# A seventh small table looked up by matmul, and the order of TensorE's work within a tile, in a recommender kernel (CIN and MLP)

### What is the reference?

```python
e = stack([tbl_f[ids[:, f]] for f in range(26)], axis=1)      # 2048 x 26 x 32
x1 = einsum('bik,bjk,hij->bhk', e, e, W1) + b1                # 128 features
x2 = einsum('bik,bjk,hij->bhk', x1, e, W2) + b2               # 128 features
z = sum(concatenate([x1, x2], axis=1), axis=-1)               # 2048 x 256
h = concatenate([z, dense_ctx], axis=1)                       # + 16
h = maximum(h @ W_top1 + b_top1, 0)                           # 512
h = maximum(h @ W_top2 + b_top2, 0)                           # 256
y = h @ W_top3
```

### Which lines change?

Table 22 (1,250 rows) moves from the gathers to the lookups: 19 gathers and 7 looked-up tables for a tile; the second lookup group has two tables, and a PSUM bank of its own. The second kind of triple products puts eight steps into one bank: a round is four first steps, four first steps, and eight second steps, and there is one second bank instead of two. All of a tile's triple products follow each other; lookups, cross sums and MLP results come behind them, and five MLP results lie between field sums. `top2` loses its own SBUF space and is loaded later into the space of `sums`; the last MLP product has 33 output partitions (32 of them unused) instead of 1; `folded` and `gram_ready` become one semaphore for each of the two tile positions. The diff, cut to its core:

```diff
 HALF = STEPS // 2
 HALVES = 2 * TILES_PER_BLOCK
 BANK_STEPS = 4
-BANKS_PER_HALF = HALF // BANK_STEPS
-BANKS_PER_TILE = 2 * BANKS_PER_HALF
-BANKS_PER_BLOCK = TILES_PER_BLOCK * BANKS_PER_TILE
+ROUND_STEPS = 2 * BANK_STEPS
+ROUNDS_PER_HALF = HALF // ROUND_STEPS
+ROUNDS_PER_TILE = 2 * ROUNDS_PER_HALF
+DONE = 3
+DONE_PER_TILE = DONE * ROUNDS_PER_TILE
+DONE_PER_BLOCK = TILES_PER_BLOCK * DONE_PER_TILE
...
-TABLES8, TABLES10 = (9, 12, 16, 17, 23), (25,)
+TABLES8, TABLES10 = (9, 12, 16, 17, 23), (22, 25)
...
+LAST_STRIP = STRIP // 2 + 1
...
-        top2 = sb("top2", [P, TOP1 // P, TOP2])
-        vecs = sb("vecs", [P, VECTORS])
+        at = WORDS8 + WORDS10
+        top2 = sums_flat[:, at:at + TOP1 // P * TOP2].rearrange("p (m n) -> p m n", n=TOP2)
+        vecs = sb("vecs", [P, VECTORS + LAST_STRIP])
...
-        acc_second = [ctx.enter_context(nc.psum_tensor(f"acc_second{i}", [P, 512], F32)) for i in range(2)]
+        acc_second = ctx.enter_context(nc.psum_tensor("acc_second", [P, 512], F32))
         acc_z = ctx.enter_context(nc.psum_tensor("acc_z", [P, 512], F32))
-        acc_look = ctx.enter_context(nc.psum_tensor("acc_look", [P, 512], F32))
+        acc_look = [ctx.enter_context(nc.psum_tensor(f"acc_look{i}", [P, 512], F32)) for i in range(2)]
         acc_mlp = [ctx.enter_context(nc.psum_tensor(f"acc_mlp{i}", [P, 512], F32)) for i in range(2)]
-        ring = [acc_z, acc_look] + acc_mlp
+        ring = [acc_z, acc_look[0]] + acc_mlp
...
-        SUMS_AFTER = 1
         FIRST_RESULTS = 4
-        EARLY_AFTER = {1: 4, 3: 5, 5: 6}
-        MIDDLE_AFTER, MIDDLE_RESULTS = 4, (0, 1)
-        LAST_RESULTS = (2, 3)
-        SUMS_BY = ((0, 9, 4), (9, 18, 5), (18, FIELDS, 6))
-        EARLY_LOOK8, EARLY_LOOK10 = 6, 2
-        IDS_AFTER = 3
+        EARLY_AFTER = {0: 4, 1: 5, 2: 6}
+        RESULTS_AT_ONCE = 2
+        SUMS_BY = ((0, 6, 2), (6, 11, 3), (11, 16, 4), (16, 21, 5), (21, FIELDS, 6))
+        EARLY_LOOK8 = 1
+        IDS_AFTER = 2
         ONEHOTS = PER8 + PER10
         RES1, RES2 = TOP1 // P, TOP2 // P
         RESULTS = RES1 + RES2 + 1
-        SMALL_LOADS = 3
+        SMALL_LOADS = 2
...
+                if t == 0:
+                    sp.wait_ge(wide_ready, 2)
+                    sp.wait_ge(wide_own, OWN_COPIES)
+                    sp.dma_start(top2, w_top2.rearrange("(m p) n -> p m n", p=P)).then_inc(top2_loaded, 16)
...
-                if look and not late_look:
-                    add_parts(i, q, 1, (q + 1) % 2, 0)
                 for h in range(2):
                     if look and h == 1:
-                        add_parts(i, q, 1, (q + 1) % 2, int(not late_look))
+                        for group in range(2):
+                            add_parts(i, q, 1, (q + 1) % 2, group)
                     x = raw[:, HALF * h:HALF * (h + 1), :]
...
-            def triple_banks(i, n):
-                half, s = divmod(n, BANKS_PER_HALF)
+            def triple_round(i, m):
+                half, s = divmod(m, ROUNDS_PER_HALF)
                 if s == 0:
                     pe.wait_ge(half_ready, i * (HALVES * HALF_STEPS) + HALF_STEPS * (half + 1))
-                wait_for(pe, triples_copied, i * (2 * BANKS_PER_BLOCK) + 2 * (n - 1) - 1)
-                for x in range(BANK_STEPS):
-                    t = BANK_STEPS * s + x
-                    for lo, hi in ((0, STRIP), (STRIP, FIRST)):
-                        ins = nc.tensor.matmul(
-                            acc_first[n % 2][lo:hi, FIELDS1 * G * x:FIELDS1 * G * (x + 1)],
-                            pairs[half % 2][:, t, lo:hi],
-                            diag[half % 2][:, t, :, :].rearrange("p j g -> p (j g)"), start=True, stop=True)
-                ins.then_inc(triples_done, 1)
-                wait_for(pe, triples_copied, i * (2 * BANKS_PER_BLOCK) + 2 * (n - 1))
-                for x in range(BANK_STEPS):
-                    t = BANK_STEPS * s + x
+                for b in range(2):
+                    wait_for(pe, triples_copied, i * DONE_PER_BLOCK + (DONE * (m - 1) + b + 1))
+                    for x in range(BANK_STEPS):
+                        t = ROUND_STEPS * s + BANK_STEPS * b + x
+                        for lo, hi in ((0, STRIP), (STRIP, FIRST)):
+                            ins = nc.tensor.matmul(
+                                acc_first[b][lo:hi, FIELDS1 * G * x:FIELDS1 * G * (x + 1)],
+                                pairs[half % 2][:, t, lo:hi],
+                                diag[half % 2][:, t, :, :].rearrange("p j g -> p (j g)"), start=True, stop=True)
+                    ins.then_inc(triples_done, 1)
+                wait_for(pe, triples_copied, i * DONE_PER_BLOCK + DONE * m)
+                for x in range(ROUND_STEPS):
+                    t = ROUND_STEPS * s + x
                     for lo, hi in ((0, STRIP), (STRIP, PADDED - FIRST)):
                         ins = nc.tensor.matmul(
-                            acc_second[n % 2][lo:hi, KEPT * G * x:KEPT * G * (x + 1)],
+                            acc_second[lo:hi, KEPT * G * x:KEPT * G * (x + 1)],
...
-                        ins = nc.tensor.matmul(acc[0:1, cols], top3[:, k:k + 1], hid2[:, k, cols],
+                        ins = nc.tensor.matmul(acc[0:LAST_STRIP, cols],
+                                               vecs[:, VEC_TOP3 + k:VEC_TOP3 + k + LAST_STRIP], hid2[:, k, cols],
                                                start=(k == 0), stop=(k == RES2 - 1))
                 ins.then_inc(mlp_done, 1)
             def tile(i, q, look=True):
-                for n in range(BANKS_PER_TILE):
-                    triple_banks(i, BANKS_PER_TILE * q + n)
-                    if n == SUMS_AFTER:
-                        sum_cross(i, q - 1)
-                        if look:
-                            look_up(i, q, 2, 0)
-                        sum_pairs(i, q - 1)
-                    if n == MIDDLE_AFTER:
-                        for r in MIDDLE_RESULTS:
-                            mlp_result(i, q - 1, r)
-                for r in LAST_RESULTS:
-                    mlp_result(i, q - 1, r)
+                for m in range(ROUNDS_PER_TILE):
+                    triple_round(i, ROUNDS_PER_TILE * q + m)
+                if look:
+                    look_up(i, q, 2, 0)
+                sum_cross(i, q - 1)
+                sum_pairs(i, q - 1)
                 if look:
                     look_up(i, q, 2, 1)
+                for r in range(RESULTS_AT_ONCE):
+                    mlp_result(i, q - 1, r)
                 for lo, hi, r in SUMS_BY:
                     sum_triples(i, q, lo, hi)
                     mlp_result(i, q - 1, r)
...
-                for n in range(BANKS_PER_TILE):
-                    triple_banks(0, BANKS_PER_TILE + n)
-                    if n == EARLY_LOOK10:
-                        look_up(0, 2, 0, 1)
-                    if n in EARLY_AFTER:
-                        mlp_result(0, 0, EARLY_AFTER[n])
-                    if n == EARLY_LOOK8:
+                for m in range(ROUNDS_PER_TILE):
+                    triple_round(0, ROUNDS_PER_TILE + m)
+                    if m == EARLY_LOOK8:
                         look_up(0, 3, 0, 0)
+                    if m == min(EARLY_AFTER):
+                        pe.wait_ge(top2_loaded, 16)
+                    if m in EARLY_AFTER:
+                        mlp_result(0, 0, EARLY_AFTER[m])
...
-            def copy_triples(i, n):
-                q, first = divmod(n, BANKS_PER_TILE)
+            def copy_triples(i, m):
+                q, first = divmod(m, ROUNDS_PER_TILE)
                 if first == 0:
                     wait_for(act, z_done, through(i, q, 2, -2))
-                act.wait_ge(triples_done, i * (2 * BANKS_PER_BLOCK) + (2 * n + 1))
-                tokens = slice(BANK_STEPS * G * n, BANK_STEPS * G * (n + 1))
+                from_token = ROUND_STEPS * G * m
+                for b in range(2):
+                    act.wait_ge(triples_done, i * DONE_PER_BLOCK + (DONE * m + b + 1))
+                    at = from_token + BANK_STEPS * G * b
+                    nc.scalar.copy(
+                        trip1[0:FIRST, :, at:at + BANK_STEPS * G].rearrange("p j (t g) -> p t j g", g=G),
+                        acc_first[b][0:FIRST, 0:BANK_STEPS * FIELDS1 * G].rearrange(
+                            "p (t j g) -> p t j g", j=FIELDS1, g=G)).then_inc(triples_copied, 1)
+                act.wait_ge(triples_done, i * DONE_PER_BLOCK + DONE * (m + 1))
                 nc.scalar.copy(
-                    trip1[0:FIRST, :, tokens].rearrange("p j (t g) -> p t j g", g=G),
-                    acc_first[n % 2][0:FIRST, 0:BANK_STEPS * FIELDS1 * G].rearrange(
-                        "p (t j g) -> p t j g", j=FIELDS1, g=G)).then_inc(triples_copied, 1)
-                act.wait_ge(triples_done, i * (2 * BANKS_PER_BLOCK) + (2 * n + 2))
-                nc.scalar.copy(
-                    trip2[0:SECOND, :, tokens].rearrange("p j (t g) -> p t j g", g=G),
```

(104 more changed lines are left out.)

### Where does the old version spend its time?

How to read it: one execution, slowest core, us unless ns; L and a number is a source line. 1 busy time by engine, 2 the same in 40 slices (tenths; PEclk the granted TensorE clock), 3 DMA queues, 4 the chain that set the end, 5 groups by cost and what they waited for, 6 DMA issues and landing times.

```text
span 480.9 us, 16953 instructions
## 1 busy us (share of the span) xinstructions
PE 441.2 (92%) x6768; PEld 411.9 (86%) x6768; DVE 376.2 (78%) x1325; ACT 190.0 (40%) x521; POOL 334.6 (70%) x328
## 2 busy tenths in 40 slices
PE   2993778898999999999999999999999999998996
PEld 1553777897999999999999999989899999997895
DVE  6989999969979889695959697896969696937600
ACT  7649432422525252525252524333252524242422
POOL 6877777777777777777777777777777777871000
PEclk9996879998999999999999999999999999999999
DMA  7611020012121202020111111111102020100000
GB/s 262 212 24 46 15 60 13 15 25 52 21 58 21 57 14 59 12 60 13 43 31 27 47 27 47 24 49 22 52 18 56 13 61 12 29 14 20 3 8 0
DMA packets 22049, 19.74 MB, mean 41 GB/s; under 512 B 7080, under 2 KB 18800, under 8 KB 22016
## 3 DMA queue, kind: packets, MB, share of 16 engines
q1 hardware_dynamic: 11776, 14.04, 9.1%
q0 software_dynamic: 10240, 5.26, 6.7%
HBM read 16.23 MB, written 0.01 MB: 34 GB/s over the span
## 4 chain that ended last, share of the span: by engine, by line
POOL 69%; issue 20%; PE 7%; DVE 2%; DMA 1%; ACT 0%; POOLq 0%; DVEq 0%
POOL rows L403 69%; PE acc_first L787 1%; PE acc_z L814 1%; PE acc_mlp L874 1%; PE acc_second L797 1%; PE acc_mlp L865 1%; DMA ids_all<-in_ids 1%; DMA rows<-in_tbl,ids_all 0%; PE acc_z L831 0%; DVE diag L634 0%; DVE pairs L637 0%; DVE raw L616 0%; PE acc_mlp L866 0%; PE acc_z L823 0%; DVE pairs L653 0%
## 5 line engine op out<-in xcount | busy, mean ns | idle before, releaser
L403 POOL DMA_INDIRECT rows<-in_tbl,ids_all x320 | 333.7, 1043 | 99.2 <-issue 97.2
L787 PE MATMUL acc_first<-diag,pairs 128*63 128x108 f32 (+1 forms) x2048 | 132.0, 265 | 16.8 <-DVE pairs L653 15.7
L787 PEld LDWEIGHTS acc_first<-diag,pairs 128*63 128x63 f32 (+1 forms) x2048 | 104.9, 139 | 25.8 <-issue 12.2
L814 PE MATMUL acc_z<-trip,weights 127*128 127x128 f32 x832 | 101.2, 276 | 1.0 <-ACT weights L983 0.6
L1024 ACT COPY trip<-acc_first 127x432 f32<-127x432 f32 x128 | 66.4, 519 | 80.5 <-PE acc_first L787 79.5
L814 PEld LDWEIGHTS acc_z<-trip,weights 127*128 127x128 f32 x832 | 96.4, 192 | 1.3 <-ACT weights L983 0.8
L797 PE MATMUL acc_second<-diag,pairs 128*64 128x40 f32 (+1 forms) x2048 | 85.9, 218 | 0.0
L797 PEld LDWEIGHTS acc_second<-diag,pairs 128*64 128x64 f32 (+1 forms) x2048 | 82.3, 125 | 0.0
L634 DVE COPY diag<-raw 32x416 f32<-32x416 f32 x128 | 71.7, 560 | 3.4 <-DVE raw L616 0.2
L616 DVE STREAM_TRANSPOSE raw<-rows 128x832 f32<-128x832 f32 x16 | 28.7, 1793 | 57.4 <-DMA rows<-in_tbl,ids_all 57.2
L637 DVE TENSOR_TENSOR pairs<-raw 128x288 f32<-128x288 f32 (+8 forms) x288 | 71.3, 319 | 0.0
(11 more groups left out here) (102 smaller groups left out, 409.0 us busy)
## 6 DMA issues: line engine op xcount, KB each, us to landing
ids_int<-in_ids_small SPq DMA_DIRECT2D x17, 384.0 KB
rows<-in_tbl,ids_all POOLq DMA_INDIRECT x320
gram<-trip SPq DMA_DIRECT2D x112, 8.5 KB
trip<-trip SPq DMA_DIRECT2D x90, 18.0 KB
weights<-in_L_rec_W SPq DMA_DIRECT2D x2, 512.0 KB, 9.3
top<-in_W_top SPq DMA_DIRECT2D x2, 512.0 KB, 9.4
pairs<-in_rows_small SPq DMA_DIRECT2D x1, 800.0 KB, 7.8
trip<-trip SPq DMA_DIRECT2D x32, 8.5 KB
```

Source lines behind the costliest of these rows:

```text
L403: nc.gpsimd.indirect_dma_start(out=rows[t % 2][:, EMB * f:EMB * (f + 1)], out_offset=None, in_=tables[f], in_offset=bass.IndirectOffsetOnA ...
L787: ins = nc.tensor.matmul(acc_first[n % 2][lo:hi, FIELDS1 * G * x:FIELDS1 * G * (x + 1)], pairs[half % 2][:, t, lo:hi], diag[half % 2][:, t ...
L814: nc.tensor.matmul(acc_z[:, cols], weights1[0:FIRST, j, :], trip1[0:FIRST, j, cols], start=(j == 0), stop=False)
```

### How long did it take before?

| What | Value |
|---|---|
| measured, median of 3 | 486.83 us |
| the profiled execution's own time | 482.63 us |
| its span in the profile | 480.9 us |
| TensorE (PE) busy | 441.2 us, 92% |
| VectorE (DVE) busy | 376.2 us, 78% |
| GpSimd (POOL) busy | 334.6 us, 70% |
| ScalarE (ACT) busy | 190.0 us, 40% |
| PE busy from 200 to 300 us, from 300 to 400 us | 99.48 us, 96.97 us |
| POOL gathers from 200 to 400 us | 152 |
| DVE, waiting for gathered rows | 57.2 us in 12 waits, the last of 10.93 us |
| start of the last tile's transpose on DVE | 435.83 us |
| PE, waiting before the last tile's first triple product | 2.57 us |

### What did the forecast say?

The prediction took GpSimd and TensorE as nearly level limits, with TensorE's own work per tile deciding once its idle time is used up. It summed 486.8 - 9 + 1 + 2 to about 481 us, range 472 to 490.

### Faster or slower?

The kernel now needs 15.5% more time.

The changed kernel took 561.41 us (median of 4, 557.4 to 564.59), the kernel before in the same series 486.39 us: 1.155 times as long, interval 1.144 to 1.165. The profiled execution's span grew from 480.9 to 556.7 us.

The account below looks back on a forecast made before the run.

Parts of the forecast that it names:

- 16 gathers fewer: GpSimd's gathers: about 21 us less at GpSimd's end, of which TensorE can give back only its remaining idle time, roughly 9 us.
- The lookup matmuls: TensorE, each tile: the new table adds ten lookup matmuls at 0.049 us each, about 0.5 us a tile.
- Fewer changes between strips and whole-width matmuls: TensorE, each tile: grouping removes two of three changes, saving 0.6 us; eight steps in a bank maybe 0.1 to 0.2 us.
- The exposed copy of the cross sums: TensorE, pair sums right behind cross sums: with no lookup between, it waits for ScalarE's copy, about 0.6 us each.
- The sum of a tile: TensorE's work per tile, savings against added costs: about level, within 0.3 us either way; 1 us carried in the total.
- VectorE's longer start: VectorE's startup: grows by perhaps 2 us, for larger 0/1 matrices and a larger split.
- The way named for a slower result: Copies and lookups paid in full, grouping saving nothing: 14 tiles of 1.1 us, 495 us; slower by over 1%: chance 0.15.

### Why was the prediction wrong?

The change made the kernel 75 us slower where 481 us, a gain of about 1%, was forecast. The main cause is one wait. TensorE's second lookup of a tile waits until VectorE has added the first lookup group of the same tile, and the change moved that addition from ahead of VectorE's first half to behind it. With only that wait relaxed (the second lookup has a bank of its own and needs only the additions of the tiles before), the changed kernel took 502.04 instead of 561.41 us. With only the addition moved, the kernel before took 532.49 (one run) instead of 485.72 us.

Point by point:

- **The step that failed: the moved addition was counted as free.** The prediction summed durations and changes of shape on TensorE and left out what VectorE must have done before each lookup, so the wait ahead of the second lookup stood at nothing. It measured 35.1 us in 12 waits. The move of a 0.64 us addition put about 11 us of products (319.63 to 330.88 us in the trace) between TensorE's first triples and its second lookup, and the second lookup (1.78 us at the lower clock) between VectorE's two halves. The turn of the loop came every 62 us instead of every 55.5 us with the wait relaxed (314.56 and 376.84 us against 224.47 and 280.10 us).
- **What the wait costs beyond itself.** Between the traces with and without it the span differs by 56.9 us. TensorE's idle time is 33.4 us of that (89.4 against 56.0 us, span less busy time). The other 23.5 us are busy time for the very same matmuls (467.3 against 443.8 us): many of the records behind a wait run at the lower granted clock. That clock fell at 8 of the 15 waits of 2.5 to 2.9 us between 157 and 472 us, not at all of them. The same twelve records of field sums took 1.56 us with the wait relaxed and 2.40 us behind a wait; a record of cross sums took from 274 to 547 ns, the two levels of 2.4 and 1.2 GHz.
- **The second step that was missing: the length of TensorE's loop.** 20 more lookup matmuls in an iteration of two tiles made TensorE stand about 2.7 us at each turn of the loop, 13.5 us in five waits. The instruction queue moved 66 packets instead of 20. With the wait relaxed and six tables, waits and extra packets were gone and the kernel took 484.16 us; in the kernel before, doing the second lookup's ten matmuls twice brought the 66 packets and took 497.38 us. Ten more matmuls of 0.048 us in each of 14 tiles, 6.7 us, don't explain the 12.6 us. From 160 to 410 us, while TensorE repeats its loop, the queue moved no packet in the kernel before and 42 in the one with the doubled matmuls. The Trainium skill ("Runtime: NRT & Kernel Launch", section "Instruction fetch mechanics") says that instructions are refilled in 16 KiB blocks and that a taken branch to a target outside the current window of two such pages forces a fetch before execution goes on. The trace agrees on the blocks: 1.08 MB in 66 packets are 16 KB each. It doesn't agree on a window of two pages: in the kernel before seven packets moved between 100 and 160 us, when TensorE came to its loop and went through it first, and the loop then repeated without a packet.
- **That 16 gathers fewer give TensorE back about 9 us of idle time: right in size, but more than eaten up.** A tile's time here runs from its first lookup to the next tile's, over 11 tiles of the loop. With the wait relaxed and six tables (20 gathers), VectorE waited for gathered rows (29.4 us in 7 waits between 200 and 400 us), and the tiles came to 8.3 us more in all than at the quickest, 25.23 us each. With seven tables VectorE has no such wait there, and each tile without a turn of the loop took 25.53 us; 19 gathers take 25.0 us at the rate seen there (152 in 200 us). But the five with a turn took 28.62 to 30.00 us, 19.0 us more in all, and the kernel took 502.04 us with seven tables against 484.16 us with six.
- **The lookup matmuls: the size was right.** 40.3 us for 840 are 0.048 us each, against the 0.049 us used. A tile without a turn of the loop grew by less than ten of them: by 0.30 us with the seventh table in the new order, by 0.43 us where they were done twice in the kernel before.
- **Fewer changes between strips and whole-width matmuls: right in direction, about half in size.** With six tables and the wait relaxed, TensorE's busy time is 435.3 instead of 441.2 us, 0.4 us a tile where 0.6 us, and 0.1 to 0.2 us for the banks, were forecast. The forecast took the price of a change from two rows, 0.41 us until the next strip and 0.62 us until a whole-width matmul; the first row holds 15 records and the second 16, so a little of the difference is the sixteenth record.
- **The exposed copy of the cross sums: the mechanism was right.** 7.7 us in 16 waits, 0.5 us each against 0.6 us. Together with the point before, it makes the new order worth nothing: 0.999 times the kernel before.
- **The sum of a tile and the start.** The forecast's own terms for a tile (0.5 us of lookups and 0.6 us of copies, less 0.6 us and 0.1 to 0.2 us of changes) come to 0.3 to 0.4 us, 4 to 6 us in 14 tiles, where it carried 1 us. Measured, the quickest tile took 25.11 us before and 25.53 us with seven tables and the wait relaxed. No row stood behind the 2 us for VectorE's longer start; TensorE came to its first lookup in the loop 2.8 us later with seven tables than with six.
- **The way named for a slower result** (copies and lookups paid in full, 495 us) was neither large enough nor the one that happened.

The two traces with the wait relaxed also show what the seventh table's 17.9 us are made of. The five turns of the loop take 19.0 us, 13.5 us of it waits. The ten lookup matmuls add 0.30 us to each of 11 tiles, 3.3 us, and the loop's first lookup comes 2.8 us later. Less the 8.3 us of late gathers, that is 16.8 of the 17.0 us by which the spans differ (499.8 and 482.8 us). Without the turns this kernel would take about 483 us, an estimate from 502.04 less 19.0; no run shows it.

What stays open: the loop's length wasn't varied without adding matmuls, and two lengths are all that was run, so where the limit lies is not shown.

### What carries over to other kernels?

When an operation is moved between two engines' loops, write down every semaphore that counts it, and follow each round trip once: what has the other engine done by then? A buffer of one's own pays only when the wait is changed with it; a condition that was needed for a shared bank stays in force until somebody takes it out. And when TensorE has a hardware loop, look at the instruction queue's packets before and after: 20 matmuls more turned a loop that repeated without a packet into one that loads instructions at each pass.

### What did the hardware show beyond that?

A loop of 470 matmul calls in an iteration repeated with 20 instruction packets in the whole run and no wait at its turn; one of 490 needed 66 packets and stood 2.1 to 2.9 us at each turn, whether those 20 were a real table or the same products done twice. The profile names that wait "issue" in one kernel and puts it down to VectorE's products in the other, though the last of those products ended after the wait (at 222.13 us, the wait at 221.79 us), so the packets show it better than the releaser. And waits of 2 to 3 us in a tile cost TensorE much of their length again in clock, though the granted clock fell at only 8 of 15 of them: 33.4 us more of idle time came with 23.5 us more of busy time for the same matmuls, 0.7 us for each.
